# Image convolution by mixed transform and Toeplitz product: four narrow product tiles and one inverse pass in place of two wide tiles and two passes

### What is the reference?

```python
B, C, H, W = 64, 192, 56, 56
def _L0_conv_ref(x, ...):                  # k: (1, C, 55, 55)
    s = (H + Kh - 1, W + Kw - 1)
    y = irfft2(rfft2(x, s) * rfft2(k[0], s)[None], s)
    y = y[..., Kh // 2:Kh // 2 + H, Kw // 2:Kw // 2 + W]
    return y + bias * x
def _gn(v, G=32, eps=1e-5):                # groups of 6 channels, all of H and W
    return (g - mean(g)) / sqrt(var(g) + eps)
x = x + _L0_conv_ref(_gn(x), ...)
x = x + _L1_conv_ref(_gn(x), ...)          # axial attention: row and column terms
```

### What does the change do?

The product's output tile, two halves of 64 partitions (all 64 images, two sets of 21 frequencies), becomes four quarters of 32 partitions (32 images, four sets of 10 or 11 frequencies), and is made twice per channel, once for each half of the images (p = 0 and 1). The inverse then needs one matmul for each half and quarter of the width instead of two that accumulate, and the two halves go to partitions 0 to 63 and 64 to 127. The image's second half moves from partition 56 to partition 64. Evictions of the product are one instruction per tile of all 56 columns; the transposes are four of 28 columns. `khat` and the Toeplitz tile keep two frequencies side by side, so that a run of the load is 896 bytes instead of 448. The statistics are taken over 3 channels at a time instead of 6. The squares of a group's six channels are added up by GpSimd (`gather`), and the vector engine sums over the width once per group. Of the six evictions of A the vector engine helps with two instead of three. The images' means are loaded by the scalar engine's queue, and the order of each engine is new.

```diff
@@ -36,25 +36,30 @@
 
 KX = KP + 2
 XW = HB * W + 8
-UH = U // 2
-VP = W // 2
-PITCH = 96
+QUARTER = 32
+U_PER = [11, 11, 10, 10]
+U_FROM = [0, 11, 22, 32]
+UQ = max(U_PER)
+VD = W // 4
 
 A_UNITS = [3, 3, 3, 3, 2, 2]
-B_UNITS = [4, 4, 4, 3, 3, 3]
-DVE_A = (0, 1, 2)
-
-STAT_CH = {2: (range(0, 4), range(4, 8), range(8, 12)), 3: (range(12, 17), range(17, 22), range(22, 26)),
-           4: (range(26, 29), range(29, 32), ())}
-PE_STEP = "B0 A0 B1 D0 A1 B2 D1 A2 B3 A3 D2 B4 A4 B5 A5 D3".split()
-PE_MEAN = "B0 A0 B1 D0 A1 B2 D1 A2 M0 B3 A3 D2 B4 A4 B5 A5 D3".split()
-PE_LAST = "B0 A0 B1 D0 A1 S0 B2 D1 A2 B3 A3 D2 B4 A4 B5 A5 D3".split()
-ACT_STEP = "B0 A0 Q0 B1 A1 B2 A2 B3 A3 B4 A4 B5 A5".split()
-ACT_MEAN = "B0 A0 Q0 B1 A1 B2 A2 B3 A3 V0 B4 A4 B5 A5".split()
-DVE_STEP = "T0 A0 T1 D0 A1 N0 D1 A2 R0 N1 S0 D2 N2 D3".split()
-DVE_MEAN = "T0 A0 T1 N0 D0 A1 N1 D1 A2 V0 R0 D2 S0 Y0 D3".split()
-DVE_LAST = "T0 A0 T1 D0 A1 D1 A2 W0 R0 S0 D2 D3".split()
-assert sum(B_UNITS) == UH and 2 * UH == U and 2 * sum(A_UNITS) == HB
+B_UNITS = [4, 4, 3]
+DVE_A = (0, 1)
+
+STAT_CH = {0: (0, range(0, 5), range(5, 10), range(10, 16)), 1: (0, range(16, 21), range(21, 26), range(26, 32)),
+           2: (1, (), (), range(0, 7)), 3: (1, range(7, 12), range(12, 17), range(17, 23)),
+           4: (1, range(23, 27), range(27, 32))}
+CS = CG // 2
+PE_STEP = "B0 A0 A1 B1 A2 B2 D0 A3 D1 A4 B3 D2 A5 B4 D3 B5".split()
+PE_MEAN = "B0 A0 A1 M0 B1 A2 B2 D0 A3 D1 A4 B3 D2 A5 B4 D3 B5".split()
+PE_LAST = "B0 B1 A0 A1 S0 B2 A2 D0 A3 D1 A4 B3 D2 A5 B4 D3 B5".split()
+ACT_STEP = "B0 A0 A1 B1 A2 B2 A3 Q0 A4 B3 A5 B4 B5".split()
+ACT_MEAN = "B0 A0 A1 V0 B1 A2 B2 A3 A4 B3 A5 Q0 B4 B5".split()
+ACT_LAST = "B0 B1 A0 A1 B2 A2 A3 Q0 A4 B3 A5 B4 B5".split()
+DVE_STEP = "H0 H1 A0 A1 R0 D0 G0 N0 D1 N1 D2 D3 G1 S0 N2".split()
+DVE_MEAN = "N0 N1 H0 V0 H1 A0 A1 D0 Y0 G0 D1 R0 D2 D3 G1".split()
+DVE_LAST = "H0 H1 A0 A1 R0 D0 W0 G0 D1 D2 D3 G1".split()
+assert sum(U_PER) == U and sum(B_UNITS) == UQ and 2 * UQ <= QUARTER and 2 * sum(A_UNITS) == HB
 
 
...
+                    src = pf[0:HC, n % DFT_BANKS, 0:2 * U * JB].rearrange("p (j r u a) -> p r a u j", j=JB, r=2, a=2)
                     e0 = LO + JB * g
                     for r in range(2):
-                        nc.scalar.activation(rows[:, :, e0:e0 + JB, r], src[:, r], ACT.Copy).then_inc(rows_made, 1)
+                        for a in range(2):
+                            ins = nc.scalar.activation(rows[:, :, e0:e0 + JB, a, r], src[:, r, a], ACT.Copy)
+                        ins.then_inc(rows_made, 1)
...
+                    dve.wait_ge(x_in[0][a], 32 * CS)
                 for b in range(HB):
-                    ins = nc.vector.bn_stats(stats[:, b, :], x[0:KP, 0, :, W * b:W * b + W])
-                ins.then_inc(st, 3)
+                    for a in range(2):
+                        ins = nc.vector.bn_stats(stats[:, a, b, :], x[0:KP, 0, CS * a:CS * a + CS, W * b:W * b + W])
+                ins.then_inc(st, len(STAT_CH))
 
 
...
                 def load_toep(par, channel):
 
                     src = khat[channel, 0:2 * W]
                     for w0, n in ((0, 48), (48, W - 48)):
-                        rows = bass.AP(tensor=src.tensor, offset=src.offset + 2 * w0, ap=[[2, n], [2 * NE, U], [1, 2 * W]])
-                        sp.dma_start(toep[w0:w0 + n, par].rearrange("w u v r -> w u (v r)"), rows).then_inc(toep_in[par], 16)
-
...
-                        sp.dma_start(x[KP + p:KP + p + 1, slot, :, 0:HB * W], row.broadcast_to([1, CG, HB * W]))\
-                            .then_inc(below_in, 16)
+                        rows = bass.AP(tensor=src.tensor, offset=src.offset + 4 * w0, ap=[[4, n], [4 * NE, U // 2], [1, 4 * W]])
+                        sp.dma_start(toep[w0:w0 + n, par].rearrange("w u v a r -> w u (v a r)"), rows).then_inc(toep_in[par], 16)
...
+                    upper, lower = (toep[r:r + W, par].rearrange("p u v a r -> p (u v a) r") for r in (0, HALF))
+                    wait(pool, gathered, it * CI + n - 3)
                     pool.wait_ge(toep_in[par], 32 * (it * (CI // NT) + n // NT + 1))
-                    nc.gpsimd.tensor_tensor(lower[:, :, :, 0], upper[:, :, :, 1],
-                                            minus[0:W].rearrange("p (u v) -> p u v", u=1).broadcast_to([W, U, W]), ALU.mult)\
+                    nc.gpsimd.tensor_tensor(lower[:, :, 0], upper[:, :, 1], minus[0:W].broadcast_to([W, U * W]), ALU.mult)\
                         .then_inc(toep_made, 1)
-                    nc.gpsimd.tensor_copy(lower[:, :, :, 1], upper[:, :, :, 0]).then_inc(toep_made, 1)
-
-                run(pool, step)
+                    nc.gpsimd.tensor_copy(lower[:, :, 1], upper[:, :, 0]).then_inc(toep_made, 1)
+
+                def gather(it, n):
+
+                    if not live(it, n):
+                        return
+                    first = n % CG == 0
+                    if live(it, n + 3):
+                        pool.wait_ge(toep_made, 2 * (it * CI + n + 4))
+                    pool.wait_ge(squared, it * CI + n + 1)
+                    if first:
+                        wait(pool, sq_summed, it * 2 + n // CG)
+                        nc.gpsimd.tensor_tensor(energy[:], square[:], ones[:].rearrange("p (o w) -> p o w", o=1)
+                                                .broadcast_to([KP, HB, W]), ALU.mult).then_inc(gathered, 1)
+                    else:
+                        nc.gpsimd.tensor_tensor(energy[:], energy[:], square[:], ALU.add).then_inc(gathered, 1)
+
+                def both(it, n):
+                    step(it, n)
+                    gather(it, n - 3)
+
+                run(pool, both, 3)
...
                     wait(pe, b_out, (it * CI + n) * NBU + k + 1 - PB_BANKS)
-                    for r in range(B_UNITS[k]):
-                        for half in range(2):
-                            u = UH * half + sum(B_UNITS[:k]) + r
-                            mm = pe.matmul(pb[HALF * half:HALF * half + B, k % PB_BANKS, 2 * W * r:2 * W * r + 2 * W],
-                                           xhat[0:KT, par, u, :], toep[0:KT, at, u].rearrange("p v r -> p (v r)"),
+                    p, t = divmod(k, len(B_UNITS))
+                    for r in range(B_UNITS[t]):
+                        for q in range(4):
+                            u = U_FROM[q] + min(sum(B_UNITS[:t]) + r, U_PER[q] - 1)
+                            mm = pe.matmul(pb[QUARTER * q:QUARTER * q + HB, k % PB_BANKS, 2 * W * r:2 * W * r + 2 * W],
+                                           xhat[0:KT, par, u, HB * p:HB * p + HB], toep[0:KT, at, u // 2, :, u % 2, :],
                                            start=True, stop=True)
                     mm.then_inc(b_mm, 1)
...
                         return
-                    part, vh = divmod(k, 2)
-                    pe.wait_ge(turned, (it * CI + n) * 2 + part + 1)
+                    pe.wait_ge(turned, (it * CI + n) * 4 + 3 + k // 2)
                     wait(pe, d_add, (it * CI + n) * ND + k - 1)
-                    for r in range(2):
-                        mm = pe.matmul(pd[0:KP, k % 2, 0:VP // 2 * HB], inv[:, 2 * vh + r, :],
-                                       prodT[:, VP // 2 * part:VP // 2 * part + VP // 2, vh + r, :],
-                                       start=(r == 0), stop=(r == 1))
+                    for p in range(2):
+                        mm = pe.matmul(pd[HALF * p:HALF * p + HALF, k % 2, 0:VD * HB], inv[:],
+                                       prodT[:, p, VD * k:VD * k + VD, :], start=True, stop=True)
                     mm.then_inc(d_mm, 1)
 
...
                     s = n // CG % 2
+                    p, t = divmod(k, len(B_UNITS))
                     if k == 0:
                         act.wait_ge(scale_out, it * 2 + n // CG + 1)
-                        wait(act, turned, (it * CI + n - 1) * 2)
+                    if t == 0:
+                        wait(act, turned, (it * CI + n - 1) * 4 + 2 * p + 2)
                     act.wait_ge(b_mm, (it * CI + n) * NBU + k + 1)
-                    size, u0 = B_UNITS[k], sum(B_UNITS[:k])
-                    for vh in range(2):
-                        src = pb[:, k % PB_BANKS, 0:2 * W * size].rearrange("p (u a v r) -> p a v r u", u=size, a=2, r=2)[:, vh]
-                        dst = prod[:, n % 2, :, 0:84].rearrange("p v (a r u) -> p a v r u", a=2, r=2)[:, vh, :, :, u0:u0 + size]
-                        ins = nc.scalar.activation(dst, src, ACT.Copy, scale=scale_of[:, s:s + 1])
-                    ins.then_inc(b_out, 1)
+                    size, i0 = B_UNITS[t], sum(B_UNITS[:t])
+                    src = pb[:, k % PB_BANKS, 0:2 * W * size].rearrange("p (u v r) -> p v r u", u=size, r=2)
+                    dst = prod[:, p, :, 0:2 * UQ].rearrange("p v (r u) -> p v r u", r=2)[:, :, :, i0:i0 + size]
+                    nc.scalar.activation(dst, src, ACT.Copy, scale=scale_of[:, s, p:p + 1]).then_inc(b_out, 1)
...
-                def bn(slot, images):
```

(74 more changed lines are left out.)

169 lines of the change are left out of this document (98 added, 71 removed).

### Where does the old version spend its time?

One profiled execution on the slowest core, in us unless ns is written; L12 is line 12 of the kernel. 1 busy time (PEld: TensorE's weight loads), 2 busy tenths in 40 slices (PEclk: granted clock), 3 DMA queues, 4 the chain that ended last, 5 costly groups with the idle time before them and its releaser, 6 DMA issues. The chain is left out here.

```text
span 5427.1 us, 123217 instructions
## 1 busy us (share of the span) xinstructions
PE 4660.7 (86%) x42958; PEld 3444.7 (63%) x42958; DVE 4221.2 (78%) x6145; ACT 3931.0 (72%) x11506; POOL 2403.2 (44%) x2162
## 2 busy tenths in 40 slices
PE   5799898998998898989999889995888888888886
PEld 3566566665665666656666566664777777777775
DVE  3588888888788877888788878875777777777777
ACT  2677777777777776777777677774787888787875
POOL 3333333333333333333333333334666666666664
PEclk7899999999999999999999999997999999999998
DMA  4688888887887787878788787857777777777775
GB/s 132 107 154 156 146 150 151 150 152 143 150 152 146 149 148 142 154 144 151 145 150 151 142 157 145 153 100 145 182 188 185 186 188 187 186 187 188 186 187 146
DMA packets 1278129, 848.80 MB, mean 156 GB/s; under 512 B 1207855, under 2 KB 1208857, under 8 KB 1276976
## 3 DMA queue, kind: packets, MB, share of 16 engines
q1 hardware_dynamic: 1277584, 841.91, 77.0%
HBM read 518.11 MB, written 320.95 MB: 155 GB/s over the span
## 5 line engine op out<-in xcount | busy, mean ns | idle before, releaser
L595 ACT ACTIVATE c_xhat<-c_pa 64x252 f32<-64x252 f32 (+1 forms) x3456 | 1387.2, 401 | 569.0 <-PE c_pa L497 538.3
L474 POOL TENSOR_TENSOR c_toep<-c_toep,c_minus 56x2352 f32<-56x2352 f32 x192 | 790.2, 4116 | 2268.8 <-DMA c_toep<-khat 2268.8
L527 PE MATMUL c_pd<-c_prodT,c_inv 128*112 128x448 f32 x3072 | 1381.1, 573 | 128.2 <-DVE c_prodT L714 128.1
L610 ACT ACTIVATE c_prod<-c_pb,c_scale_of 128x224 f32<-128x224 f32 (+1 forms) x2304 | 889.9, 447 | 389.2 <-PE c_pb L514 373.9
L497 PE MATMUL c_pa<-c_fwd,s_x 114*64 114x168 f32 x12288 | 1119.9, 314 | 29.4 <-DMA s_x<-c_below 26.6
L514 PE MATMUL c_pb<-c_toep,c_xhat 120*64 120x112 f32 x16128 | 1003.9, 263 | 145.9 <-ACT c_xhat L595 113.7
L514 PEld LDWEIGHTS c_pb<-c_toep,c_xhat 120*64 120x64 f32 x16128 | 856.1, 138 | 417.6 <-issue 403.7
L497 PEld LDWEIGHTS c_pa<-c_fwd,s_x 114*64 114x64 f32 x12288 | 823.9, 138 | 303.1 <-issue 275.1
L527 PEld LDWEIGHTS c_pd<-c_prodT,c_inv 128*112 128x112 f32 x3072 | 491.3, 180 | 601.3 <-issue 545.6
L1080 PE MATMUL t_psum<-t_xT,t_weights 112*112 112x192 f32 x3584 | 782.2, 347 | 1.5 <-DVE t_E L1387 1.5
L726 DVE TENSOR_TENSOR s_x<-c_pd,s_x 112x448 f32<-112x448 f32 x768 | 478.3, 623 | 364.7 <-PE c_pd L527 352.1
(11 more groups left out here) (139 smaller groups left out, 4672.5 us busy)
## 6 DMA issues: line engine op xcount, KB each, us to landing
c_toep<-khat SPq DMA_DIRECT2D x192, 882.0 KB
s_x<-in_x SPq DMA_DIRECT2D x192, 784.0 KB, 5.9
x<-s_x SPq DMA_DIRECT2D x192, 784.0 KB, 11.1
t_x<-x SPq DMA_DIRECT2D x128, 672.0 KB, 5.4
out<-t_x SPq DMA_DIRECT2D x128, 672.0 KB, 5.5
t_x<-x SPq DMA_DIRECT2D x128, 504.0 KB, 4.4
out<-t_x SPq DMA_DIRECT2D x128, 504.0 KB, 5.5
c_toep<-khat SPq DMA_DIRECT2D x192, 147.0 KB
```

What stands on the lines that cost most here:

```text
L474: nc.gpsimd.tensor_tensor(lower[:, :, :, 0], upper[:, :, :, 1], minus[0:W].rearrange("p (u v) -> p u v", u=1).broadcast_to([W, U, W]), ALU ...
L527: mm = pe.matmul(pd[0:KP, k % 2, 0:VP // 2 * HB], inv[:, 2 * vh + r, :], prodT[:, VP // 2 * part:VP // 2 * part + VP // 2, vh + r, :], sta ...
L595: ins = nc.scalar.activation(dst, src, ACT.Copy)
L610: ins = nc.scalar.activation(dst, src, ACT.Copy, scale=scale_of[:, s:s + 1])
```

### How long did it take before?

| | |
|---|---|
| time, median of 3 runs | 5435.21 us (5427.09 to 5435.3) |
| the profiled execution's own time | 5428.86 us |
| its span | 5427.1 us |
| mean granted TensorE clock | 0.953 |
| PE busy | 4660.7 us (86%) |
| DVE busy | 4221.2 us (78%) |
| ACT busy | 3931.0 us (72%) |
| POOL busy | 2403.2 us (44%) |
| DMA | 848.80 MB, 1278129 packets, 1207855 of them under 512 B |

### What was predicted before the run?

The tensor engine bounds the convolution at 16.4 us a channel; the limit moves to three engines at 13 to 13.7. With waits 16.1 instead of 18.3 us, 420 us off, about 10 given back: 5025 us, range 4840 to 5270.

### Faster or slower?

New time over old: 1.0064, so slower.

| | before | after |
|---|---|---|
| time, median of 7 runs each | 5440.78 us | 5473.52 us (5464.37 to 5488.93) |
| ratio, 95% interval | | 1.0064 (1.0052 to 1.0075) |
| span of the profiled execution | 5427.1 us | 5462.7 us |
| mean granted TensorE clock | 0.953 | 0.906 |
| PE / DVE / ACT / POOL busy | 4660.7 / 4221.2 / 3931.0 / 2403.2 us | 4374.4 / 4068.7 / 4036.5 / 3172.1 us |

What follows compares the result with a forecast made beforehand.

Steps and rivals of the forecast that it cites:

- 2.2 us less: Convolution: a channel takes 16.1 us instead of 18.3; over 192 channels 420 us off.
- The inverse falls from 7.2 to 3.6 us: Tensor engine, per channel: half as many matmuls of half the width, if two run together in neighbouring column halves.
- the product stays near 5.2: Tensor engine, per channel: from 42 pairs to 44 fours, near 5.2 + 0.2 us if four run together.
- the forecast's route to a slower kernel: Four narrow matmuls don't run together: product 10.4 us, tensor engine 18.2 us a channel, about 5650 us; slower 0.11.
- Vector engine 13.7 us: Per channel, from 14.9: transposes +1.05, eviction given away -0.96, sum of squares -1.65, statistics +0.4.
- scalar engine 13.0: Per channel, from 13.2: eviction taken over +0.9, product evictions -1.1; about 13.0 us.
- Double-length product evictions: Scalar engine: twelve of 4.6 us in all become six of double length, -1.1 us if about 0.2 each is fixed.
- the eviction taken over: Scalar engine takes one of the vector engine's three evictions: +0.9 us a channel.
- 16.1 us a channel: Convolution: down from 18.3 us, with three engines at 13 to 13.7 us, each waiting more for the others.
- the 16.4 us of work before: Tensor work per channel in the old kernel's convolution, taken as the limit, with 1.9 us of waits.
- The waits are of one kind, engines close to each other: Convolution: with three engines at 13 to 13.7 us a channel, each waits more for the others.
- The preamble gives back about 10 us: Preamble: smaller filter evictions cost about 10 us of the gain.

Runs made afterwards that it cites:

- both edits: The changed kernel with the statistics' chain in the middle of the step and the product's fourth quarter left out; 5353.53 us, ratio to before 0.9866.

### Why was the prediction wrong?

**The main cause.** The tensor engine's work fell, by less than forecast, but it ran at the lower clock for longer and it waited more. Per channel, between 400 and 3400 us, work as at the full clock fell from 16.26 to 13.87 us; the time added by stretches at half clock rose from 0.34 to 1.23 us, and idle time from 1.78 to 3.42 us. -2.38 + 0.88 + 1.64 = +0.14 us, about nothing, where 2.2 us less were forecast. The longest of the new waits are for the tensor engine's own instructions, 199.3 us in 3000 against 2.0, and for the statistics' chain ahead of the group's mean, 151.9 against 42.9.

Point by point:

- *The inverse falls from 7.2 to 3.6 us, the product stays near 5.2: 13.0 us of work.* The mechanism is right, the size short by 0.9 us. The inverse's group fell from 590.7 to 319.8 us in 1500 us, and four narrow product matmuls do run side by side: leaving out a quarter of them did not shorten the ordinary step (14.8 to 15.2 us). As at the full clock, the inverse came to 3.8 us a channel and the product to 5.7 (7.0 and 5.2 before), and all the tensor work to 13.87. So the forecast's route to a slower kernel, 10.4 us of product, did not happen; the kernel became slower in another way.
- *Vector engine 13.7 us, scalar engine 13.0.* Both low: 2330.65 / 162.0 = 14.4 and 2248.79 / 162.0 = 13.9 us. The vector engine's start was low already, 14.9 for 2472.24 / 163.2 = 15.1 us in this stretch. Two additions of the statistics, once in a group, take 1.4 and 1.3 us on average instead of 0.27, while GpSimd writes a Toeplitz tile (0.4 us a channel); holding GpSimd back gave 0.27 again. Double-length product evictions saved 4.6 - 3.9 = 0.7 us instead of 1.1, and the eviction taken over cost 1.0.
- *16.1 us a channel, which is 13.0 of tensor work and leaves 3.1 for waits among three engines at nearly the same load.* This is the step that failed. The waits as a sum were sized well (3.42 measured). What the forecast did not count is the clock: a tensor engine with more and longer waits is granted 1.2 GHz for more of the time, and the shorter work is done at a mean clock of 0.90 instead of 0.98. Its term was carried along unseen in the 16.4 us of work before (0.34 us) and grew to 1.23. Of the 2.4 us by which a channel exceeds the forecast, 1.2 stand there, 0.9 in the work and 0.3 in the waits.
- *The waits are of one kind, engines close to each other.* Wrong in kind, so that their sum came out near is luck. 1.23 us a channel were waits for no engine but for instructions, which hardly existed before (0.01), with 514 instead of 329 matmul and weight-load instructions a channel; with 426 they were 0.71 us. 0.94 us were the group's mean matmul, which the new order puts fourth in its step, ahead of work that is ready; 0.60 were evictions of A by the vector engine.
- *The preamble gives back about 10 us.* The number is right, 9; that it is the smaller evictions of the filter stage was not isolated.

**What the runs can and can't settle.** Moving the group's statistics to the middle of the step took 81 us off, holding GpSimd back during them 63 us, a quarter fewer product matmuls 94 us, the first and the last together only 108 us. So the chain of statistics at the group's end costs time, which is shown, and so is a part of it: GpSimd's work on the Toeplitz tile, which held two of its additions for 1.4 and 1.3 us instead of 0.27. For the instructions it is shown that the waits are for them (97 of the 98 ended 1.2 to 2.4 us after an instruction packet arrived) and that fewer instructions make them shorter (199.3 us in 3000 down to 119.1); how much of the 94 us is theirs is not, as in the same run the two additions were free of GpSimd too (281 and 265 ns). Each relief is partly waited for elsewhere, above all for the vector engine's evictions of A, whose waits rose from 97 to 180 or 224 us. And the share of the clock is an account, not a price: with the wait for the mean filled by idle matmuls the time at half clock fell from 580 to 454 us and the kernel took 5499.96 us, ratio 1.0074 to before, no better than the 1.0064 of the change; with the same matmuls behind that wait it fell to 468 us and the ratio was 1.0205. The tensor engine's speed behind that wait is thus not alone on the path; there the vector engine, which has run the statistics first, is late with the transposes and evictions too. The best of these kernels, with both edits, would by its ratio take 5366 us beside the 5473.52 of the change, still about 340 us above the forecast of 5025; what would bring them was not found.

### What carries over to other kernels?

When a change takes work off the engine that is the limit, ask what the engine will do in the gaps that open: for the tensor engine longer waits went with more time at the lower clock (580 us of 3000 instead of 130), so forecast the time at each level and not only busy time. A step of a schedule that a chain of small instructions feeds (here statistics, mean, root, scale) must be placed where the chain has had time; moved to the front of a step it stops all work behind it (151.9 us of waits here, 21.4 with the chain in the middle). And replacing wide matmuls by more narrow ones that run together keeps the array's time but not the number of instructions: look at the waits that no engine ends, and whether an instruction packet has arrived just before they end. An edit that is meant for one cause can shift another, so read the waits of every run and not only its time.

### What did the runs show of the hardware?

- Four matmuls of 32 output partitions run together as two of 64 do: 32 instructions of 112 columns took 1.02 us after, 16 took 0.94 to 0.99 us before.
- Small two-input additions of the vector engine (120x64) take 0.27 us alone and 1.4 and 1.3 us on average, in one case 2.83, beside GpSimd's making of a tile from SBUF to SBUF with instructions of 4.1 and 2.3 us. Of the two additions ahead of the mean, 28 of 54 took over 0.5 us in 3000, and each of these ended 0.12 to 0.14 us after the GpSimd instruction beside it.
- The tensor engine can lack instructions. With 182 instruction packets of 16.4 KB in 1500 us, against 122, it had 98 issue waits of up to 6.7 us in 3000 us, against two, and 97 of them ended 1.2 to 2.4 us after a packet arrived. With a quarter fewer product matmuls the waits (up to 10.3 us) stood almost only behind the jump back to the loop's start, 111.3 of 119.1 us.
- The clock fell to half within a wait of 7.21 us and stayed there for 10.2 us in all, 7.8 of them behind the wait. With 126.6 us of filler ahead of 27 such waits the time at half clock was 126 us less, with the same filler behind them 113 us less.
